# Two-layer gated attention and MLP kernel: two PSUM banks in turn at the end, steps moved to VectorE, output stores begun by ScalarE, a new order

### What is the reference?

```python
def reference(x, ctx, mask, g_xattn, g_ffn, ...):
    x = x + tanh(g_xattn[0]) * L0_xattn(layernorm(x), ctx, mask, mask, Wq, bq, Wk, bk, Wv, bv)  # 16 heads, softmax over 256
    x = x + tanh(g_ffn[0])   * L0_ffn(layernorm(x), w_r, b_r, w1, b1, w2, b2)   # top half by score: w2 @ gelu(w1 @ x)
    x = x + tanh(g_xattn[1]) * L1_xattn(layernorm(x), ctx, ctx, gamma)          # 8 heads
    x = x + tanh(g_ffn[1])   * L1_ffn(layernorm(x), lut, gate_idx, up_idx, down_idx)
    # L1_ffn: down(silu(gate(x)) * up(x)), inner width 688, weights lut[idx]
    return x
```

### Which lines change?

Five things are changed. The gate and up products of the second MLP take the banks `pg` and `pf` in turn for the last three pairs (before: the last alone). The maximum scores of the second attention take `mxp` and `exq` in turn for the last two pairs (before: the last alone). The store of an output tile is begun by ScalarE right behind its copy (before: by SyncE as a step of its own). VectorE gets code for `splitq1` and `inner2`, and in the new lists it does `splitq1.7`, `inner2.7` (both halves), `scale2.6`, `scale3.5` and `scale3.6`, which GpSimd did. The lists of all five engines are in a new order, with other places and counts of filling matmuls. The loads of the second attention's query rows are in two halves before and after.

```diff
         def up_bank(p, c):
-            return (pg, pf)[c % 2 if p == NP - 1 else 0]
+            return (pg, pf)[c % 2 if p >= NP - 3 else 0]
 
         def max_banks(i, p, k):
-            return (mxp, exq)[k % 2 if (i, p) in ((0, 0), (1, NP - 1)) else 0]
+            return (mxp, exq)[k % 2 if (i, p) in ((0, 0), (1, NP - 2), (1, NP - 1)) else 0]
 ...
-                elif name in ("out0", "out1"):
-                    i, L = layer(name)
-                    sp.wait_ge(outputs_copied[i], L.NT * p + k + 1)
-                    if k == 0 and p >= 2:
-                        sp.wait_ge(outputs_gathered[i], 16 * (p - 1))
-                        sp.wait_ge(denominators_gathered[i], 16 * (p - 1))
-                    sp.dma_start(outputs[i][p % 2][4 * k:4 * k + 4], OG[:, k % 2, :]).then_inc(outputs_stored[i][k % 2], 16)
 ...
-                elif (i, p) == (1, NP - 1) and k > 0:
+                elif i == 1 and p >= NP - 2 and k > 0:
 ...
-                    elif k % 2 == 0 and p < NP - 1:
+                    elif k % 2 == 0 and p < NP - 3:
                         pe.wait_ge(silu_ready, OC * p + c)
 ...
                     nc.scalar.copy(OG[:, k % 2, :], pv[:, :]).then_inc(outputs_copied[i], 1)
+                    act.wait_ge(outputs_copied[i], L.NT * p + k + 1)
+                    if k == 0 and p >= 2:
+                        act.wait_ge(outputs_gathered[i], 16 * (p - 1))
+                        act.wait_ge(denominators_gathered[i], 16 * (p - 1))
+                    act.dma_start(outputs[i][p % 2][4 * k:4 * k + 4], OG[:, k % 2, :]).then_inc(outputs_stored[i][k % 2], 16)
 ...
+                elif name == "splitq1":
+                    dve.wait_ge(norm_steps[2], 8 * (p + 1))
+                    if p > 0:
+                        dve.wait_ge(q_stored[1], Q_STORES[1] * p)
+                    nc.vector.tensor_scalar(qhl[1][:, 0, :], flat(xnm), 1.0, 0.0, ALU.mult, ALU.add).then_inc(q_split[1], 1)
+                    dve.wait_ge(q_split[1], 2 * p + 1)
+                    nc.vector.tensor_tensor(qhl[1][:, 1, :], flat(xnm), f32(qhl[1][:, 0, :]), ALU.subtract).then_inc(q_split[1], 1)
+                elif name == "inner2":
+                    dve.wait_ge(gelu_squared, 2 * p + k + 1)
+                    nc.vector.tensor_scalar(gz, gz, 0.044715, 1.0, ALU.mult, ALU.add).then_inc(gelu_inner, 1)
+                    dve.wait_ge(gelu_inner, 4 * p + 2 * k + 1)
+                    nc.vector.tensor_tensor(gz, gz, half(z, k), ALU.mult).then_inc(gelu_inner, 1)
```

The end of two lists, VectorE's and GpSimd's, before and after:

```diff
 "dve":
-        invert1.6 add3.5 resid1.6.0-1 stats3.6.0-2 hidden3.6.0-9 invert1.7 hidden3.6.10-11 resid1.7 add3.6 resid1.7.1 stats3.7.0-2 scale3.7
+        hidden3.5.8 max1.7.6 hidden3.5.9 max1.7.7 hidden3.5.10-11 invert1.6 shift1.7 resid1.6 add3.5 resid1.6.1 stats3.6.0-2 scale3.6 hidden3.6.0-8
+        invert1.7 hidden3.6.9-11 resid1.7 add3.6 resid1.7.1 stats3.7.0-2 scale3.7 hidden3.7.0-11 add3.7
 "pool":
-        stats1.7 inner2.7.0-1 stats2.7 splitq1.7 stats3.5 scale3.5 stats3.6 scale3.6 stats3.7
+        scale2.5 splitq1.5 stats1.6 splitk1.6 stats3.4 scale3.4 inner2.6.0-1 splitk1.7 stats2.6 splitq1.6 stats1.7 stats2.7 stats3.5 stats3.6 stats3.7
```

More of the change, by code:

```diff
@@ L111 @@
     "sp": """
[L112 to L123, removed]
@@ L184 @@
-    "act": """
-        query0b.0 gates.0 key0b.0 index.0 query0b.1 key0b.1 index.0.1-2 place.0 shift0.0 exp0.0 place.0.1 exp0.0.1-3 index.0.3 exp0.0.4-5 out0.0
-        exp0.0.6-7 place.0.2 exp0.0.8 query0b.2 exp0.0.9-10 out0.0.1 exp0.0.11-12 out0.0.2 exp0.0.13-15 index.0.4-5 out0.0.3 place.0.3 key0b.2
-        place.0.4 shift0.1 index.0.6 place.0.5 query0b.3 picked.0 exp0.1.0-1 square2.0 exp0.1.2-3 tanh2.0 index.0.7 exp0.1.4 square2.0.1 out0.1
-        exp0.1.5 tanh2.0.1 exp0.1.6-9 out0.1.1 exp0.1.10-11 place.0.6 exp0.1.12-13 index.0.8 out0.1.2 exp0.1.14-15 out0.1.3 place.0.7 key0b.3 shift0.2
-        values1b.0 picked.1 shift1.0 exp0.2 square2.1 exp0.2.1-2 tanh2.1 exp0.2.3 square2.1.1 exp0.2.4 tanh2.1.1 exp0.2.5 place.0.8 exp0.2.6-7 out0.2
-        query0b.4 exp0.2.8-10 out0.2.1 exp0.2.11-13 out0.2.2 exp0.2.14-15 out0.2.3 exp1.0.0-5 out1.0 exp1.0.6-7 key0b.4 out1.0.1 shift0.3 values1b.1
-        picked.2 shift1.1 square2.2 exp0.3.0-1 tanh2.2 exp0.3.2 square2.2.1 exp0.3.3 tanh2.2.1 exp0.3.4 turned3.0 exp0.3.5 tanh3.0 exp0.3.6 out0.3
-        exp0.3.7 query0b.5 exp0.3.8 tanh3.0.1 exp0.3.9 out0.3.1 exp0.3.10-11 tanh3.0.2 exp0.3.12-13 tanh3.0.3 exp0.3.14 out0.3.2 exp0.3.15 out0.3.3
-        tanh3.0.4 exp1.1.0-2 tanh3.0.5 exp1.1.3 out1.1 exp1.1.4 key0b.5 exp1.1.5-6 shift0.4 exp1.1.7 values1b.2 shift1.2 picked.3 out1.1.1 exp0.4
-        square2.3 exp0.4.1-2 tanh2.3 exp0.4.3 square2.3.1 query0b.6 exp0.4.4 tanh2.3.1 exp0.4.5 out0.4 exp0.4.6-8 turned3.1 exp0.4.9 out0.4.1 tanh3.1
-        exp0.4.10-12 tanh3.1.1 out0.4.2 exp0.4.13-15 tanh3.1.2 out0.4.3 exp1.2 tanh3.1.3 exp1.2.1-4 tanh3.1.4 out1.2 exp1.2.5 key0b.6 exp1.2.6
-        tanh3.1.5 exp1.2.7 shift0.5 values1b.3 out1.2.1 picked.4 exp0.5 shift1.3 exp0.5.1 square2.4 exp0.5.2 tanh2.4 exp0.5.3 square2.4.1 exp0.5.4
-        tanh2.4.1 query0b.7 exp0.5.5 out0.5 exp0.5.6-7 turned3.2 exp0.5.8-9 tanh3.2 out0.5.1 exp0.5.10-11 tanh3.2.1 exp0.5.12-13 out0.5.2 exp0.5.14-15
-        tanh3.2.2 out0.5.3 exp1.3.0-1 tanh3.2.3 exp1.3.2-4 out1.3 key0b.7 exp1.3.5 tanh3.2.4 exp1.3.6-7 tanh3.2.5 shift0.6 out1.3.1 values1b.4
-        shift1.4 exp0.6 picked.5 exp0.6.1-2 square2.5 exp0.6.3 tanh2.5 exp0.6.4 out0.6 square2.5.1 exp0.6.5 tanh2.5.1 exp0.6.6-9 turned3.3 out0.6.1
-        exp0.6.10 tanh3.3 exp0.6.11 out0.6.2 exp0.6.12-13 tanh3.3.1 exp0.6.14 tanh3.3.2 exp0.6.15 shift0.7 exp1.4 tanh3.3.3 out0.6.3 exp1.4.1-2
-        tanh3.3.4 exp1.4.3-4 out1.4 exp1.4.5-7 tanh3.3.5 exp0.7 out1.4.1 exp0.7.1-5 out0.7 exp0.7.6 values1b.5 exp0.7.7 picked.6 exp0.7.8 shift1.5
-        exp0.7.9 out0.7.1 exp0.7.10-11 square2.6 exp0.7.12 tanh2.6 exp0.7.13 out0.7.2 exp0.7.14 square2.6.1 exp0.7.15 turned3.4 out0.7.3 tanh2.6.1
-        tanh3.4 exp1.5.0-1 tanh3.4.1 exp1.5.2 tanh3.4.2 exp1.5.3-4 tanh3.4.3 exp1.5.5 out1.5 tanh3.4.4 exp1.5.6-7 tanh3.4.5 picked.7 square2.7
-        out1.5.1 tanh2.7 square2.7.1 values1b.6 tanh2.7.1 shift1.6 exp1.6.0-2 turned3.5 exp1.6.3 tanh3.5 exp1.6.4-5 tanh3.5.1 out1.6 exp1.6.6
-        tanh3.5.2 exp1.6.7 tanh3.5.3 values1b.7 out1.6.1 tanh3.5.4-5 shift1.7 exp1.7.0-4 turned3.6 exp1.7.5 tanh3.6 out1.7 exp1.7.6-7 tanh3.6.1
-        out1.7.1 tanh3.6.2-5 turned3.7 tanh3.7.0-5""",
@@ L242 @@
-    "pool": """
-        stats0.0 splitq0.0 splitk0.0 stats0.1 scale0.1 splitq0.1 stats0.2 scale0.2 splitk0.1 splitq0.2 splitk0.2 stats1.0 stats0.3 scale0.3 inner2.0
-        splitq0.3 inner2.0.1 splitk1.0 stats2.0 splitq1.0 splitk0.3 stats1.1 stats0.4 scale0.4 inner2.1 splitk1.1 ones1.0 inner2.1.1 splitq0.4
-        stats2.1 scale2.1 splitq1.1 splitk0.4 stats1.2 stats0.5 scale0.5 inner2.2.0-1 stats3.0 splitk1.2 splitq0.5 stats2.2 scale2.2 splitq1.2
-        splitk0.5 stats1.3 stats0.6 scale0.6 inner2.3.0-1 splitk1.3 splitq0.6 stats3.1 scale3.1 stats2.3 scale2.3 splitq1.3 splitk0.6 stats1.4
-        stats0.7 inner2.4 splitk1.4 inner2.4.1 stats3.2 scale3.2 splitq0.7 stats2.4 scale2.4 splitq1.4 splitk0.7 stats1.5 splitk1.5 inner2.5.0-1
-        stats3.3 scale3.3 stats2.5 scale2.5 splitq1.5 stats1.6 splitk1.6 inner2.6 stats3.4 scale3.4 inner2.6.1 stats2.6 scale2.6 splitq1.6 splitk1.7
-        stats1.7 inner2.7.0-1 stats2.7 splitq1.7 stats3.5 scale3.5 stats3.6 scale3.6 stats3.7""",
+        loadx.0 loadx.1 storeq0.0 loadx.2 storek0.0 loadc0.0 loadc0.1 loadq0.0 loadk0.0 weights.0 weights.1 storeq0.1 loadc1.0 storek0.1 loadq0.1
@@ new lines @@
+        loadk0.1 shift0.0 weights.2 storeq0.2 weights.3 gather0.0 invert0.0 loadc0.2 spread0.0 loadq0.2 loadx.3 storek0.2 loadk0.2 shift0.1 storeq0.3
+        storek1.0 loadk1.0 storeq1.0 loadq1.0 gather0.1 invert0.1 loadc0.3 spread0.1 loadq0.3 loadx.4 storek0.3 shift0.2 loadk0.3 loadc1.1 storek1.1
+        loadk1.1 storeq0.4 storeq1.1 shift1.0 loadq1.1 gather0.2 invert0.2 loadc0.4 spread0.2 loadq0.4 storek0.4 loadx.5 gather1.0 loadk0.4 invert1.0
+        shift0.3 spread1.0 loadc1.2 storek1.2 storeq0.5 loadk1.2 shift1.1 storeq1.2 loadq1.2 gather0.3 invert0.3 loadc0.5 spread0.3 loadq0.5 loadx.6
@@ new lines @@
+        storek0.5 shift0.4 loadk0.5 loadc1.3 gather1.1 add3.0 invert1.1 spread1.1 shift1.2 storek1.3 storeq0.6 loadk1.3 storeq1.3 loadq1.3 gather0.4
+        loadc0.6 invert0.4 loadq0.6 spread0.4 storek0.6 loadx.7 shift0.5 loadk0.6 gather1.2 invert1.2 spread1.2 add3.1 loadc1.4 storek1.4 loadk1.4
+        shift1.3 storeq0.7 storeq1.4 loadq1.4 gather0.5 loadc0.7 invert0.5 spread0.5 loadq0.7 storek0.7 loadk0.7 shift0.6 gather1.3 invert1.3 loadc1.5
+        spread1.3 storek1.5 add3.2 shift1.4 loadk1.5 storeq1.5 loadq1.5 gather0.6 invert0.6 shift0.7 spread0.6 gather1.4 loadc1.6 invert1.4 spread1.4
@@ new lines @@
+    "act": """
+        gates.0 query0b.0 key0b.0 index.0.0-1 query0b.1 key0b.1 index.0.2 place.0 shift0.0 place.0.1 exp0.0.0-1 index.0.3 exp0.0.2-5 out0.0 exp0.0.6-7
```

(65 more changed lines are left out.)

148 lines of the change are left out of this document (56 added, 92 removed).

### What did one profiled run look like?

The page is one execution under the profiler, slowest core; times in us unless marked ns, Lnnn a source line. Parts: engine busy times, 40 slices in busy tenths (PEclk is TensorE's granted clock), DMA queues, the critical chain, the costliest instruction groups (busy, mean ns, idle before and its releaser), DMA issues.

```text
span 731.7 us, 13259 instructions
## 1 busy us (share of the span) xinstructions
PE 649.8 (89%) x5210; PEld 393.4 (54%) x5227; DVE 487.8 (67%) x918; ACT 298.0 (41%) x404; POOL 177.8 (24%) x180
## 2 busy tenths in 40 slices
PE   4999798998799978998999799889999999999787
PEld 2454344643465555556555555556555666565565
DVE  5896557786877578858876787477856367554232
ACT  1104431542145625653554256525566643243301
POOL 4600104320253024303631134013401441301000
PEclk9999999999999999999999899898999999999999
DMA  7877535045525671565465535563252435221100
GB/s 184 282 220 198 86 99 169 31 127 192 170 92 168 197 227 44 186 210 151 127 195 164 166 95 187 160 195 95 83 173 68 161 91 192 86 87 47 45 30 15
DMA packets 63150, 100.53 MB, mean 137 GB/s; under 512 B 10592, under 2 KB 20832, under 8 KB 63088
## 3 DMA queue, kind: packets, MB, share of 16 engines
q1 hardware_dynamic: 63088, 99.68, 44.5%
HBM read 56.02 MB, written 42.86 MB: 135 GB/s over the span
## 4 chain that ended last, share of the span: by engine, by line
PE 48%; DVE 16%; DMA 15%; issue 9%; ACT 4%; POOL 4%; SPq 4%; POOLq 0%; DVEq 0%; ACTq 0%
PE pg L642 17%; PE pv L642 8%; PE pf L642 8%; PE mxp L642 7%; DVE mx L1101 6%; DMA Dc<-recips 3%; PE exq L642 3%; ACT P L969 2%; PE pa L642 2%; DMA Dn<-outputs 2%; DMA recips<-Dn 2%; DMA outputs<-OG 1%; DMA QT<-q_rows 1%; DMA KT<-k_rows 1%; DMA k_rows<-ngs 1%
## 5 line engine op out<-in xcount | busy, mean ns | idle before, releaser
L1101 DVE TENSOR_REDUCE mx<-mxp 128x4 f32<-128x1024 f32 x180 | 220.0, 1222 | 92.6 <-PE mxp L642 91.7
L969 ACT ACTIVATE P<-exq 128x1024 f32<-128x1024 f32 x188 | 192.3, 1023 | 144.7 <-PE exq L642 133.1
L642 PE MATMUL mxp<-KT,QT 26*128 26x256 f32 (+1 forms) x720 | 91.3, 331 | 28.4 <-DVE mx L1101 10.8
L642 PE MATMUL pv<-P,V 128*16 128x256 f32 (+1 forms) x1536 | 101.3, 385 | 1.6 <-ACT P L969 1.3
L642 PEld LDWEIGHTS mxp<-KT,QT 26*128 26x128 f32 (+1 forms) x720 | 54.9, 187 | 82.5 <-DVE mx L1101 42.7
L642 PE MATMUL exq<-QT,KT 28*128 28x256 f32 (+1 forms) x752 | 95.7, 332 | 2.3 <-ACT P L969 1.6
L642 PE MATMUL pg<-V,arena 128*128 128x512 bf16 (+1 forms) x279 | 70.5, 391 | 1.9 <-issue 0.8
L1271 POOL TENSOR_TENSOR rstd<-rstd,mhalf 128x2 f32<-128x2 f32 x32 | 23.7, 742 | 198.4 <-DVE rstd L1023 198.1
L642 PEld LDWEIGHTS exq<-QT,KT 28*128 28x128 f32 (+1 forms) x752 | 57.3, 187 | 23.5 <-ACT P L969 12.5
L642 PEld LDWEIGHTS pv<-P,V 128*16 128x16 f32 (+1 forms) x1536 | 37.6, 100 | 42.1 <-issue 10.4
L642 PE MATMUL pg<-arena,wg 128*128 128x256 f32 (+1 forms) x180 | 50.0, 400 | 8.8 <-DVE arena L1236 6.5
(11 more groups left out here) (123 smaller groups left out, 846.7 us busy)
## 6 DMA issues: line engine op xcount, KB each, us to landing
KT<-k_rows SPq DMA_DIRECT2D x16, 1024.0 KB, 5.8
q_rows<-qhl SPq DMA_DIRECT2D x48, 256.0 KB, 4.1
k_rows<-khl SPq DMA_DIRECT2D x48, 256.0 KB
outputs<-OG SPq DMA_DIRECT2D x48, 256.0 KB, 3.6
QT<-q_rows SPq DMA_DIRECT2D x8, 1024.0 KB, 7.0
QT<-q_rows SPq DMA_DIRECT2D x16, 512.0 KB, 4.5
ctx<-in_ctx SPq DMA_DIRECT2D x16, 256.0 KB, 3.8
Oc<-outputs SPq DMA_DIRECT2D x16, 256.0 KB, 3.5
```

The costliest lines, as they stand in the source:

```text
L642: return nc.tensor.matmul(o, l, r, start=start, stop=stop, skip_group_check=True)
L969: nc.scalar.activation(P[:, u % PR:u % PR + w, :].rearrange("p u t -> p (u t)"), exp_banks(i, p, k)[:, 512 * (u % 2):512 * (u % 2) + 512 * ...
L1101: nc.vector.tensor_reduce(mx[i][:, b, :, c:c + 5:4].rearrange("p s u -> p u s"), max_banks(i, p, k)[:, :].rearrange("p (u s t) -> p u s t" ...
```

### How fast was the old version?

| | before |
|---|---|
| median of 3 runs | 737.07 us |
| the profiled execution, its time / its span | 733.5 us / 731.7 us |
| TensorE matmul busy | 649.8 us (89%) |
| VectorE busy | 487.8 us (67%) |
| ScalarE busy | 298.0 us (41%) |
| GpSimd busy | 177.8 us (24%) |
| mean granted TensorE clock | 0.976 |
| the chain that ended last | PE 48%, DVE 16%, DMA 15%, issue 9%, ACT 4%, POOL 4% |

### Did it help?

New time over old: 1.012, so slower.

The kernel after took 743.74 us (median of 4 runs, 740.1 to 746.9) beside 736.56 us of before (4 runs, 731.36 to 743.59). The ratio is 1.012 with a 95% interval of 1.0066 to 1.0173: slower by about 9 us, where 724 us was forecast. The ratio compares executions in the usual, faster state of the chip alone, which leaves out the 743.59 of before, so it isn't quite the quotient of the two medians.

A forecast was written before the change was run, and what follows sets the result against it. TensorE was taken to bound 40 to 600 us, a chain hopping between engines the end. End 13 us won, stores on ScalarE 3 us lost, middle 3 us won: net 13 us, 724 us, range 711 to 736.

The forecast's parts named there:

- The new order of the long middle I put at 3 us won.: Long middle, TensorE busy nearly throughout from 40 to 600 us: new order and SyncE's earlier loads win 3 us.
- together 13 us: End of the kernel, where the chain hops between engines: all terms there, taken together, win 13 us.
- The pieces of pair 6's second MLP and the reciprocal behind them: Pair 6's MLP: two banks remove about five waits of 1.38 us; reciprocal and residual move up; 4.5 us won.
- two banks for maximum scores: Pair 6's maximum scores: two banks hide the 0.52 us matmul, up to 4 us over eight, 2 counted.
- scaling on VectorE: Layer norm scaling of pairs 5 and 6: from 2.42 us on GpSimd to 0.74 on VectorE, 3.4 us won.
- GELU steps: GELU steps of pair 7 and scale2.6 shorten likewise by moving to VectorE; 1 us counted.
- pair 5's pieces: Pair 5's MLP pieces, interleaved with attention: two banks give 2 us.
- Against this ... I count 3 us: 48 stores on ScalarE: 16 us of issue plus copy waits before exponentials; ScalarE 41% busy, so 3 us lost.
- The strongest way to the other side: Middle loses 20 us, kernel takes 744 us: ScalarE's stores delay exponentials in every attention stage, fillers stand in the way.

### Why was the prediction wrong?

**The main cause.** The new order of the lists loses some 20 us between 90 and 626 us, and the end gives back 9.6 of them. With the end's parts alone (the two bank rules and the steps moved to VectorE), in the old order, the kernel was faster than before (726.7 us beside 731.8, ratio 0.992); with the output stores alone given to ScalarE, in the old order, it was level (ratio 1.004, with an interval that holds 1); the whole change was slower (743.7 beside 736.6, ratio 1.012). What is left for the loss is the order. Two edits of SyncE's new list win it back. The fixed rows of the second attention are four stores of 256 KB to DRAM. With them begun when no output store is under way, the ratio to before went from 1.012 to 1.003. With, besides, the store of pair 3's queries put behind the stores and loads of the second attention's first pair, it went to 0.995: together worth 1.7%, more than the whole loss.

**"The new order of the long middle I put at 3 us won."** This is the step that failed: the middle lost 20 us. It was a guess with no row behind it. Lateness against before, by the exponentials of the two traces, says where. At pair 0's last exponential the kernel after is 7.0 us ahead, as its fixed rows come later. It is 5.0 us late at pair 1's first: in between stand the fixed rows, beside which two output stores of 2.0 us took 19.0 and 15.0 us, since half of their packets went only behind them. It is 7.5 us late at the second attention's first exponential, 14.0 at the eighth, 16.4 when pair 5's second attention begins and 20.2 at its end.

Not all that the two edits win back was newly lost: before had the fixed rows in its way too, at another store. With their step put back to its old place the new kernel stayed at a ratio of 1.014, and was level with before at pair 1's exponentials but 21.8 us late at pair 5's. Nor is the wait at the store of pair 3's queries all new. SyncE stood 24.5 us there, but it stood 23.4 us in the same stretch before, at the store of the second attention's keys; TensorE's idle time in front of that attention's first scores was 4.07 us where before had 1.89. The rest is spread over the later stages, and isn't settled by a run. Even the kernel with both edits, 10.2 us ahead of before at the last exponential of pair 2's first attention, was 8.0 us behind it at the last one of pair 5's second. One such place is read from the trace: the new order has the key projection of pair 4 in front of the last exponential scores of the second attention's first pair, and it waits 3.42 us for its context, which in before was there. After, and then before:

```profile
266.76 2.07 PE L630 MATMUL pa<-ctx,wk 128*128 128x256 f32 x4 [3.42 <-DMA mden<-in_mrow]
```

```profile
255.61 1.13 PE L642 MATMUL pa<-ctx,wk 128*128 128x256 f32 x4
```

These exponentials took 18.5 us from first to last instead of 12.1, and still 17.5 in the kernel with both edits. The product itself took 2.07 us instead of 1.13, at the lower clock. That this wait causes the 6.4 us is argued, not tried.

**The clock, which the prediction left out.** With a mean granted clock of 0.976 before and 0.959 after, and two levels of 1.2 and 2.4 GHz, TensorE was at the lower one for twice 2.4% of 731.7 us, 35 us, and twice 4.1% of 742.3 us, 61 us. The 26 us more cost at most half of that, 13 us, and only where the matmuls were what is waited for. In the new kernel the first stretch at the lower level, 105 to 115 us, began within 10.29 us of idle TensorE. Over all runs the mean clock was 0.93 to 0.97 with the new order and 0.95 to 0.98 with the old one (in the profiled executions 0.93 to 0.96, and 0.976 to 0.984). The Trainium skill counts it in the same way ("TensorE: Matmul & The Clock Gate", section "Terms": the penalty is about the time at the low clock times the share of pulses left out); no run here separates the clock's part from that of the waits that bring it down.

**The end, "together 13 us".** The direction was right. The pieces of pair 6's second MLP and the reciprocal behind them were put at 4.5 us. From the kernel's last exponential to the end it took 5.0 us less in the new kernel and 5.3 us less in the old order with the new end (from the last output copy, 4.8 and 4.3). The other 8.5 us (two banks for maximum scores 2, scaling on VectorE 3.4, GELU steps 1, pair 5's pieces 2) stand ahead of it: from pair 5's last exponential to the kernel's last, 4.6 us less in the new kernel and 2.1 us less in the old order. The over-sized terms are among the steps off GpSimd and the maximum scores: from pair 5's last exponential to pair 6's first it took 28.1 us before and 28.0 after, and 26.9 in the old order with the new end. No run tells these terms apart. The scaling itself went from 2.42 to about 0.74 us as counted, so the likely reason is that most of what got shorter stood beside other work that ended at the same time.

**"Against this ... I count 3 us" for stores on ScalarE.** With that alone changed in the kernel before, the time was 737.1 us beside 734.3, 0.4% with an interval that holds zero. That is 3 us, the size of the term, but it can't be told from nothing. A store is begun 0.03 us behind its copy instead of 2.07; against it stand the 0.33 us that each of the 48 takes on ScalarE.

**The strongest way to the other side** was named with 744 us, by a middle that loses 20 us, and that is the time and the loss that came. That the numbers agree is luck in part. Of the two reasons given, the first, exponentials late behind ScalarE's stores, is not what the runs show: the stores cost 0.4%, and moving loads and stores in SyncE's list won 1.7%. The second, filling matmuls in the way, was tried by no run. The forecast gave this way too little room, as if an order that hadn't been read were no risk: its range ended at 736 us. The 1.2% lies within the 2% to which it gave 0.54, but as a loss where a win was forecast.

### What carries over to other kernels?

When a change exchanges the order of every list, read each list for the one thing that a good cost estimate of its steps doesn't show: which small transfer somebody waits for stands beside or behind a slow one. Here four 256 KB stores that were begun at 84 us and first read at 167 us made a 2 us store take 15, and a store that had to wait for its data held up a load that was urgent. Price a new order by a range on both sides, not by a small win, and try the parts of a joined change one at a time: here the small part at the end was worth having and the order that came with it was not.
